# Two feed-forward weight quarters asked for by GpSimd instead of ScalarE, and the gates worked out in two parts

## What was changed

The requests for the third and fourth weight quarter leave ScalarE's queue, where they stood between the last normalization and the stores of the output. They go to GpSimd, which issues them after its sum of chunk 3 and of chunk 7, with the same waits in front of them, and one more for the last eviction of "b" before the fourth quarter. The function that worked out the gates is cut in two: `gates_top` runs where the whole did, and `gates_weigh` one unit later. The operations and their order are the same.

```diff
         for c in range(NB):
             add_bias(e, s, c, B, S)          # GpSimd
+
+            if c == 3:
+                for b in range(2):
+                    e.wait_ge(S[f"x2s{b}"], 16 * (8 * s + 8))
+                e.wait_ge(S["ap"], ln_second(s, NT - 1) + 1)
+                load_quarter(e, B["wf"], D_["wfb"], 2, S["wfl2"])
+            if c == 7:
+                for b in range(2):
+                    e.wait_ge(S[f"mt{b}"], 16 * (8 * s + 8))
+                e.wait_ge(S["pp_ev"], unit_b(s, NB - 1) + 1)
+                load_quarter(e, B["wf"], D_["wfb"], 3, S["wfl3"])
...
             norm(e, ln_second(s, i), B[f"x2r{i % 2}"], B[f"xm{i % 2}"], B, S)   # ScalarE
-
-        for b in range(2):
-            e.wait_ge(S[f"x2s{b}"], 16 * (8 * s + 8))
-        e.wait_ge(S["ap"], ln_second(s, NT - 1) + 1)
-        e.wait_ge(S["wfb"], 256)
-        load_quarter(e, B["wf"], D_["wfb"], 2, S["wfl2"])
-        for b in range(2):
-            e.wait_ge(S[f"mt{b}"], 16 * (8 * s + 8))
-        load_quarter(e, B["wf"], D_["wfb"], 3, S["wfl3"])
         for c in range(NB):
             if c == 11:
                 gate_exp(e, s, 3, B, S)
...
-def gates(e, s, g, B, S):
+def gates_top(e, s, g, B, S):                # 12 operations: top two of the logits, their difference
...
+def gates_weigh(e, s, g, B, S):              # waits for ScalarE's exp, then 9 operations: the weights, and xA times them
...
     if u in XA_AT:
         gate_logits(e, s, XA_AT[u], B, S)
         if XA_AT[u] % 4 == 3:
-            gates(e, s, XA_AT[u] // 4, B, S)
+            gates_top(e, s, XA_AT[u] // 4, B, S)
+    if u - 1 in XA_AT and XA_AT[u - 1] % 4 == 3:
+        gates_weigh(e, s, XA_AT[u - 1] // 4, B, S)
```

More of the change, by code:

```diff
@@ L814, in gate_logits @@
         x.then_inc(S["gate"], 1)
-def gates(e, s, g, B, S):
+G_GL, G_EQ, G_FIRST, G_SECOND, G_REST = 0, 32, 64, 96, 128
+G_M1, G_M2, G_LOW, G_D, G_EX, G_DEN, G_P1 = 160, 164, 168, 172, 176, 180, 184
+def gates_top(e, s, g, B, S):
     gt = B["gt"]
@@ L828, in gates @@
     iota = bass.AP(B["cst"], CST_IOTA8, [[CST_NCOL, P], [0, 4], [1, 8]])
-    gl, eq, first, second, rest = 0, 32, 64, 96, 128
-    m1, m2, low, d, ex, den, p1 = 160, 164, 168, 172, 176, 180, 184
+    gl, eq, first, second, rest = G_GL, G_EQ, G_FIRST, G_SECOND, G_REST
+    m1, m2, low, d = G_M1, G_M2, G_LOW, G_D
     def col(c):
@@ L862, in gates, with mat, vec, col @@
     e.tensor_tensor(col(d), col(m2), col(m1), ALU.subtract).then_inc(S["gate"], 1)
+def gates_weigh(e, s, g, B, S):
+    gt = B["gt"]
+    n = GATE_N * (4 * s + g)
+    first, second, ex, den, p1 = G_FIRST, G_SECOND, G_EX, G_DEN, G_P1
+    def mat(c):
+        return bass.AP(gt, c, [[188, P], [8, 4], [1, 8]])
+    def vec(c):
+        return bass.AP(gt, c, [[188, P], [1, 4], [0, 8]])
+    def col(c):
+        return gt[:, c:c + 4]
     e.wait_ge(S["gexp"], 4 * s + g + 1)
```

## The program it belongs to

```python
x = x + attn(layernorm(x))             # q, k, v: x @ W.T; scores clipped to +-1024, + mask; softmax; @ Wo
x = x + ffn(layernorm(x))

def ffn(x):                            # K = 2
    base = x @ W.T + b
    logits = x @ gate_w.T + gate_b                     # 8 experts
    topk_logits, topk_idx = top_k(logits, K)
    gates = softmax(topk_logits)
    xA = einsum('nd,erd->ner', x, lora_A)
    delta = einsum('ner,eor->neo', xA, lora_B)
    return base + sum(take(delta, topk_idx) * gates)
```

## Where the time went without the edit

| | before |
|---|---|
| time, median of 3 runs | 2806.34 us (2799.14 to 3247.81) |
| time of the profiled execution | 2797.73 us |
| its span, slowest core (core 7) | 2796.2 us |
| spans of the 8 cores | 2766.8 to 2796.2 us |
| TensorE busy | 2720.9 us (97%) |
| VectorE busy | 1524.7 us (55%) |
| ScalarE busy | 1039.9 us (37%) |
| GpSimd busy | 390.3 us (14%) |
| granted TensorE clock, slowest core | 0.995 |

### One profiled run, no edit

How to read it: one execution, slowest core, us unless ns; L and a number is a source line. 1 busy time by engine, 2 the same in 40 slices (tenths; PEclk the granted TensorE clock), 3 DMA queues, 4 the chain that set the end, 5 groups by cost and what they waited for, 6 DMA issues and landing times.

```text
span 2796.2 us, 57777 instructions; the slowest of 8 cores (2766.8 to 2796.2 us)
## 1 busy us (share of the span) xinstructions
PE 2720.9 (97%) x18052; PEld 1581.9 (57%) x18052; DVE 1524.7 (55%) x3544; ACT 1039.9 (37%) x2166; POOL 390.3 (14%) x796
## 2 busy tenths in 40 slices
PE   5999999999999999989999999999999999998999
PEld 4666666666655544434466666666666555443444
DVE  6566777666677644421124566666666775442211
ACT  5575666444455412100004554444444543120000
POOL 0011011111111000124311111001110100001432
PEclk9999999999999999999999999999999999999999
DMA  9265565564655587776633232222221257779453
GB/s 273 66 132 117 125 138 125 92 93 71 94 78 123 165 218 210 184 214 193 193 75 55 41 57 34 34 41 41 41 41 26 36 160 195 198 195 206 145 160 121
DMA packets 262610, 335.81 MB, mean 120 GB/s; under 512 B 176176, under 2 KB 176304, under 8 KB 251952
## 3 DMA queue, kind: packets, MB, share of 16 engines
q1 hardware_dynamic: 215376, 170.96, 26.0%
q0 software_dynamic: 21312, 85.53, 17.8%
q10 hardware_dynamic: 25632, 75.62, 7.5%
HBM read 284.41 MB, written 92.27 MB: 135 GB/s over the span
## 4 chain that ended last, share of the span: by engine, by line
PE 89%; DMA 4%; DVE 4%; issue 2%; SPq 1%; ACT 0%; DVEq 0%; ACTq 0%; POOL 0%; POOLq 0%
PE pp L1084 31%; PE pp L1080 15%; PE pp L1007 14%; PE pp L1025 13%; PE pz L1141 7%; PE ps L1156 7%; DMA zTt<-xm1t 2%; DMA xb4t<-x 1%; PE pp L1031 1%; PE pz L1046 1%; DMA out<-cx0t 1%; DMA cx0t<-x2d 1%; DVE x2r0t L786 0%; DMA x2d<-x2r0t 0%; DVE bs1t L741 0%
## 5 line engine op out<-in xcount | busy, mean ns | idle before, releaser
L1084 PE MATMUL pp<-xnTt,wqt 128*128 128x512 bf16 x2048 | 517.4, 379 | 0.0
L1084 PE MATMUL pp<-xnTt,wkt 128*128 128x512 bf16 x2048 | 517.1, 379 | 0.0
L1080 PE MATMUL pp<-wvt,xnTt 128*128 128x256 bf16 x4096 | 511.9, 273 | 3.4 <-DMA wvt<-wv 3.4
L1025 PE MATMUL pp<-wft,zTt 128*128 128x512 bf16 x2048 | 467.4, 382 | 29.5 <-DVE cx0t L797 25.3
L1007 PE MATMUL pp<-wot,zTt 128*128 128x512 bf16 x2048 | 458.1, 379 | 6.0 <-DVE x2r0t L786 4.6
L1080 PEld LDWEIGHTS pp<-wvt,xnTt 128*128 128x128 bf16 x4096 | 398.6, 98 | 71.2 <-issue 4.0
L1025 PEld LDWEIGHTS pp<-wft,zTt 128*128 128x128 bf16 x2048 | 200.2, 98 | 273.4 <-issue 38.7
L1007 PEld LDWEIGHTS pp<-wot,zTt 128*128 128x128 bf16 x2048 | 197.5, 98 | 232.2 <-issue 9.4
L1084 PEld LDWEIGHTS pp<-xnTt,wqt 128*128 128x128 bf16 x2048 | 198.8, 98 | 180.3
L1084 PEld LDWEIGHTS pp<-xnTt,wkt 128*128 128x128 bf16 x2048 | 198.2, 98 | 181.0
L952 DVE TENSOR_SCALAR sp0t<-ps 128x512 f32<-128x512 f32 (+3 forms) x384 | 221.0, 576 | 124.1 <-PE ps L1156 92.1
(11 more groups left out here) (220 smaller groups left out, 2947.3 us busy)
## 6 DMA issues: line engine op xcount, KB each, us to landing
wvt<-wv POOLq DMA_DIRECT2D x16, 1024.0 KB, 9.2
wqt<-wq POOLq DMA_DIRECT2D x32, 512.0 KB, 5.3
wkt<-wk POOLq DMA_DIRECT2D x32, 512.0 KB, 5.9
wot<-wobd SPq DMA_DIRECT2D x32, 512.0 KB, 7.1
x2d<-x2r0t ACTq DMA_DIRECT2D x16, 1024.0 KB, 7.1
x2d<-x2r1t ACTq DMA_DIRECT2D x16, 1024.0 KB, 6.5
xq0t<-x SPq DMA_DIRECT2D x8, 1024.0 KB, 6.4
xq1t<-x SPq DMA_DIRECT2D x8, 1024.0 KB, 6.3
```

The source lines that it names most:

```text
L1025: e.matmul(pp[:, :], B["zT"][:, z:z + 128], B["wf"][:, og * 8192 + dc * 512:og * 8192 + (dc + 1) * 512], start=(dc == 0), stop=False)
L1080: r = e.matmul(pp[:, 0:256], B["xnT"][:, o:o + 128], B["wv"][:, dc * 256:(dc + 1) * 256], start=(dc == 0), stop=(dc == NDC - 1))
L1084: r = e.matmul(pp[:, :], B["w" + kind][:, dc * DH:(dc + 1) * DH], tokens, start=(dc == 0), stop=(dc == NDC - 1))
```

## Measured

The kernel now needs 0.58% less time.

The change made the kernel a little faster, and less than forecast: the ratio to the kernel before is 0.9942, with a 95% interval of 0.9924 to 0.996, so about 16 us (0.0058 x 2803.64, the median of the kernel before over 12 runs beside it). The median of all 12 runs of the changed kernel, 2832.01 us (2779.64 to 3258.57), stands above that of before because half of them were disturbed by a lower granted clock; the ratio leaves such runs out, and the other six took 2779.64 to 2793.09 us. The forecast was 2774 us, in a range of 2758 to 2796.

What follows compares the result with a forecast made beforehand. TensorE is busy for 97% of the span, so only its waits can be won: 25.3 + 7.9 = 33 us, plus about 3 us, less 2 to 4 us per sequence, leaves 29 us less: 2774 us, range 2758 to 2796.

Steps and rivals of the forecast that it cites:

- The wait beside the gates: Output projection: TensorE's 4.6 + 3.3 us waiting for VectorE's evictions should vanish with the gates in two parts, 7.9 us.
- The wait for the sums: Feed-forward stage: TensorE's 25.3 us wait for VectorE's sums should go, as stores and reloads run during the last transpose.
- What the crowding gives back: Feed-forward start: up to eight 256 KB stores crowd the transpose and third quarter, costing 2 to 4 us per sequence.
- the matmuls that ran slow after each stop: TensorE after each stop: matmuls taking 5.31 instead of 3.62 us, about 3 us more to be gained.
- The strongest way against it: Feed-forward start: transpose over 15 us later, GpSimd's sums and last quarter late, TensorE waits over 20 us per sequence; about 2815 us.

## Review

### Why the prediction's range held although its terms did not

The forecast was 29 us less (2774 us, in a range of 2758 to 2796); measured were about 16 us less (ratio 0.9942, interval 0.9924 to 0.996). The direction held and the range held the time, but in part by luck: the move of the requests, which was to bring most of the gain, brought none, and the split of the gates brought more than twice its term for a reason that was not forecast.

**The main cause.** The gain comes from the gates in two parts, and chiefly from one group of four of them. With the gates split and both quarters still asked for by ScalarE (the split alone) the kernel ran at 0.9924 of the time before [0.9892, 0.9956]; with the quarters asked for by GpSimd and the gates in one go (the move alone) at 1.0 [0.998, 1.0021]. With the split alone but the third group of gates (tiles 8 to 11) whole again, it was back at 0.9989 [0.9964, 1.0014]. The move, added to the split, brought no gain that can be measured (0.9942 against 0.9924, intervals that overlap).

**The wait beside the gates, put at 7.9 us.** The forecast counted what TensorE waited for VectorE's evictions beside the gates. That wait vanished, as forecast, but the split was mis-sized: alone it gained about 21 us. VectorE works out the third group of gates just before the eviction that completes the second-last row. In one go that holds the row back by 1.6 us in the first sequence and 1.3 us in the second, and with it the row's transpose and, in the mean of the 8 cores, SyncE's loads of the first eight residual chunks and the bias. The last row's transpose keeps its time, 5.6 to 5.9 us behind the first feed-forward unit in the mean. So the loads reach further into the last transpose: it took 18.7 us in the mean before, 12.1 us with the split alone and 19.9 us with the third group whole. The stage hangs on that transpose, through the fourth quarter and the stores behind it, so TensorE's wait for the sum of the ninth chunk fell from 25.3 to 9.2 us on the slowest core with the split alone. That the group's place does this is shown. That it does so through these loads is argued: within a kernel the transpose is longer on the cores where they come later (6.1 to 8.5 us against 12.7 to 15.0 us in the first sequence of the split alone), but no run moved them alone.

**The wait for the sums, 25.3 us.** The forecast had it gone once stores and reloads ran beside the last transpose instead of behind it. It was gone, and bought nothing. The move alone turned it into 39.9 us of waiting for the third quarter on the slowest core.

**What the crowding gives back, put at 2 to 4 us per sequence.** This is the term that failed. The step was right in kind (the stores crowd the transpose and the third quarter, which has little to spare) and several times too small: on the slowest core TensorE waited for the quarter 6.5 us in the first sequence and 21.9 us in the second. Before the change the DMA engines of the slowest core were already busy for 0.82 of the 80 us around the start of the feed-forward stage in the first sequence (0.77 of 100 us in the second), and with the stores beside the transfers the slowest part of the third quarter took up to 39.3 us, against 24.4 us at most before. That the stores do it was shown twice: with the first eight of each sequence cut to 8 of their 128 tokens, the third quarter landed in 13.2 us in the mean instead of 20.5 us and no core waited for it; with the first store held back until the quarter had landed, it took 9.9 us. In that second run GpSimd still asked for the quarter, so its queue is not the cause. With the third quarter asked for by ScalarE, ahead of the stores on one queue, and the fourth by GpSimd, the kernel ran at 0.9879 [0.9835, 0.9923]: the quarter first, the stores behind it.

The forecast also added about 3 us for the matmuls that ran slow after each stop. The changed kernel still stops once in each sequence, and the 16 matmuls behind the stop took 6.6 and 5.9 us on its slowest core, so this term was not gained either.

The Trainium skill says on its page "DMA: Bandwidth & Descriptors", section "Issuing engines are not separate DMA queues", that transfers run on the same 16 DMA engines and interleave whichever engine starts them, and in "Queues, rings and completion order" that each DMA engine takes turns between the queues that have work, packet by packet. The traces agree in what they can show: a third queue with stores in it lengthened the mean landing of the quarter's slowest part from 10.6 us (split alone) to 20.5 us (split and move), and putting quarter and stores on one queue, the quarter ahead, brought it to 13.1 us. How the turns are shared was not measured.

**The slowest core.** The forecast read one core's trace. The last transpose took between 8.0 and 27.6 us over cores and sequences before the change, and between 10.9 and 40.2 us after. Four cores of the changed kernel waited under 3 us in the stage and ended at 2753 to 2756 us; the mean span over the eight cores fell by 19 us (2783.8 to 2764.4), that of the slowest by 7.3 us in the profiled executions.

**The strongest way against it** (the crowded transpose ends over 15 us later, GpSimd stands behind it, and the kernel takes 2815 us) happened in part, on one core in one sequence: the transpose took 40.2 us there, 12.6 us more than the longest of before, and GpSimd stood still for 27.1 us. TensorE then waited for the third quarter, which landed later still than the sum that GpSimd had held up. The 2815 us were not reached.

### What to carry to other kernels

A wait that ends on a transfer may only move to another transfer when it is asked for earlier, if the DMA engines are already busy in that stretch (here for about 0.8 of it); look at how busy they are there, and who is last, before counting the whole wait as a gain. Decide which transfer must land first and let the others stand behind it, on the same queue if need be: here, stores that nobody waited for soon cost more beside a load that TensorE needed than behind it. And a small delay on a side engine should be followed to the transfers that it starts: a row held back by 1.3 to 1.6 us near the end of the output projection, once in each of two sequences, cost about 18 us (0.9989 against 0.9924).

### What the runs showed of the hardware

- One transpose of a 128 x 2048 bf16 tile took 4.4 to 4.6 us to land for the second-last row (means of the eight kernels), and 6 to 40 us for the last, which ran beside the loads of the feed-forward stage and, in some kernels, its stores.
- The time of that last transpose is very uneven between cores that run the same program: 8.4 us on one core and 25.9 us on another in the second sequence of one execution (split alone).
- After stops of 4 to 22 us the 16 matmuls of the next feed-forward unit took 4.9 to 6.9 us instead of 3.62 us (all cores of the eight kernels); the granted clock was 0.94 of the 2.4 GHz level in the 80 us around such a stop before the change, and 1.00 in the stretches without one.
